# Attention hops of a graph network: weights, their transposes and the sums moved one or two pipeline steps later

### What is the reference?

```python
for _ in range(N_HOPS):            # 3
    h = agg[head]; t = agg[tail]   # head, tail: the edges' ends
    left = h @ q_w
    right = jnp.tanh(rel * t @ k_w)            # rel = edge_emb[edge_type]
    att = jnp.sum(left * right, axis=1)
    seg_max = jax.ops.segment_max(att, head, num_segments=n)
    e = jnp.exp(att - seg_max[head])
    seg_sum = jax.ops.segment_sum(e, head, num_segments=n)
    msg = (e / seg_sum[head])[:, None] * rel * t
    summed = jax.ops.segment_sum(msg, head, num_segments=n)
    agg = summed / jnp.maximum(cnt, 1.0)[:, None]
    agg = agg / jnp.maximum(jnp.linalg.norm(agg, axis=1, keepdims=True), 1e-12)
    out = out + agg + entity_emb
```

### What was edited?

The exponentials that make the weights move from lag 3 to lag 4, and from the end of ScalarE's step to its beginning. The weights' transpose moves from lag 4 to 5, its copy out of PSUM likewise, the matmuls of the sums from 4 to 6, the addition into `acc` from 5 to 7. On TensorE the product with `k_w` now comes ahead of the weights' transpose. `rt` becomes a ring of eight groups, `att` and `fade` rings of four; a wait for the exponentials moves from the scan to before the minimum. The hop's loops are unrolled eight steps instead of four. To make room, small tensors are placed in ones that are no longer in use.

```diff
+HOP_UNROLL = 8
-                rt = tensor(ctx, f"rt{hop}", [P, UNROLL, GROUP, WIDE])
+                rt = tensor(ctx, f"rt{hop}", [P, HOP_UNROLL, GROUP, WIDE])
-                att = tensor(ctx, f"att{hop}", [P, 2, GROUP, P])
+                att = tensor(ctx, f"att{hop}", [P, UNROLL, GROUP, P])
...
 # VectorE
-                    if s.live(5):
-                        q = load_sections(s, mybir.EngineType.DVE, at_wide, (z.sections - 1) * WIDE, 5)
-                        s.wait_ge((s_acc, done(5)), (s_fade, done(5)), (s_taken, lambda i: GROUP * (i - 5)))
+                    if s.live(7):
+                        q = load_sections(s, mybir.EngineType.DVE, at_wide, (z.sections - 1) * WIDE, 7)
+                        s.wait_ge((s_acc, done(7)), (s_fade, done(7)), (s_taken, lambda i: GROUP * (i - 7)))
...
                     if s.live(3):
-                        s.wait_ge((s_att, done(3)), apart=True)
+                        s.wait_ge((s_exp, done(3 + UNROLL, GROUP)), (s_att, done(3)), apart=True)
                     least_of(0)
...
-                        s.wait_ge((s_min, done(3, GROUP)), (s_exp, done(3 + UNROLL, GROUP)))
+                        s.wait_ge((s_min, done(3, GROUP)))
                         e.tensor_tensor_scan(low[:, g4, 1:GROUP + 1], parted[:, cols], tile_low[:, g2, :], low[:, g4, 0:1], ALU.add, ALU.min)\
...
 # TensorE, after the products with window (lag 3)
-                    if s.live(4):
-                        g2 = s.slot(4, 2)
-                        s.wait_ge((s_exp, done(4, GROUP)), (s_ets, done(5)))
+                    if s.live(2):
+                        s.wait_ge((s_rts, done(2)), (s_th, done(3)))
+                        e.matmul(bank[b_kw][:, :], k_sb[:, :], rtt[:, s.slot(2, 2), :], start=True, stop=True).then_inc(s_kw.h, 1)
+                    if s.live(5):
+                        g2 = s.slot(5, 2)
+                        s.wait_ge((s_exp, done(5, GROUP)), (s_ets, done(6)))
                         for t in range(GROUP):
                             mm = e.transpose(bank[b_et][:, t * P:t * P + P], weight[:, g2, t, :], ident[:, :])
                         mm.then_inc(s_et.h, 1)
-                    if s.live(2):
-                        s.wait_ge((s_rts, done(2)), (s_th, done(3)))
-                        e.matmul(bank[b_kw][:, :], k_sb[:, :], rtt[:, s.slot(2, 2), :], start=True, stop=True).then_inc(s_kw.h, 1)
...
-                    if s.live(4):
-                        s.wait_ge((s_ets, done(4)), (s_taken, done(5, GROUP)))
+                    if s.live(6):
+                        s.wait_ge((s_ets, done(6)), (s_taken, done(7, GROUP)))
...
 # ScalarE
                     if s.live(4):
-                        s.wait_ge((s_et, done(4)), (s_acc, done(6)))
-                        e.activation(weight_t[:, s.slot(4, 2), :, :].rearrange("p t d -> p (t d)"), bank[b_et][:, :], ACT.Copy).then_inc(s_ets.h, 1)
+                        g2, g4 = s.slot(4, 2), s.slot(4, UNROLL)
+                        s.wait_ge((s_low, done(4)), (s_et, done(6)))
+                        for t in range(GROUP):
+                            e.activation(weight[:, g2, t, :], att[:, g4, t, :], ACT.Exp, scale=-1.0, bias=low[:, g4, t + 1:t + 2]).then_inc(s_exp.h, 1)
+                        s.wait_ge((s_fall, done(4)), (s_taken, done(4 + UNROLL, GROUP)))
+                        e.activation(fade[:, g4, :], fall[:, g2, :], ACT.Exp).then_inc(s_fade.h, 1)
                     if s.live(2):
                         s.wait_ge((s_kw, done(2)), (s_att, done(4)))
                         e.activation(right[:, s.slot(2, 2), :], bank[b_kw][:, :], ACT.Tanh).then_inc(s_th.h, 1)
+                    if s.live(5):
+                        s.wait_ge((s_et, done(5)), (s_acc, done(7)))
+                        e.activation(weight_t[:, s.slot(5, 2), :, :].rearrange("p t d -> p (t d)"), bank[b_et][:, :], ACT.Copy).then_inc(s_ets.h, 1)
...
-                deep = 8
+                deep = 9
-                        pipeline(e, f"he{hop}", tensor_hop, z.slot_groups, deep, (UNROLL, GROUP * UNROLL, 16 * GROUP))
+                        pipeline(e, f"he{hop}", tensor_hop, z.slot_groups, deep, HOP_RATES, HOP_UNROLL)
```

More of the change, by code:

```diff
@@ L22 @@
 BATCH = 2
+HOP_RATES = tuple(HOP_UNROLL * n for n in (1, 2, GROUP, 2 * GROUP, 4 * GROUP))
 WIDE = P + 1
@@ L1658, in gnn_two_layers @@
                 mask = tensor(ctx, f"mask{hop}", [P, UNROLL, GROUP, P], BF16)
-                rt = tensor(ctx, f"rt{hop}", [P, UNROLL, GROUP, WIDE])
+                rt = tensor(ctx, f"rt{hop}", [P, HOP_UNROLL, GROUP, WIDE])
                 rtt = tensor(ctx, f"rtt{hop}", [P, 2, BANK])
                 right = tensor(ctx, f"right{hop}", [P, 2, BANK])
-                att = tensor(ctx, f"att{hop}", [P, 2, GROUP, P])
[L1663 to L1666, removed]
+                att = tensor(ctx, f"att{hop}", [P, UNROLL, GROUP, P])
+                tile_low = below[:, 0:8].rearrange("p (g t) -> p g t", t=GROUP)
+                low = below[:, 8:28].rearrange("p (g t) -> p g t", t=GROUP + 1)
+                fall = below[:, 32:40].rearrange("p (g t) -> p g t", t=GROUP)
+                fade = below[:, 64:80].rearrange("p (g t) -> p g t", t=GROUP)
                 weight = tensor(ctx, f"weight{hop}", [P, 2, GROUP, P])
                 weight_t = tensor(ctx, f"weight_t{hop}", [P, 2, GROUP, P])
-                turned = tensor(ctx, f"turned{hop}", [P, 2, BANK])
-                norm = tensor(ctx, f"norm{hop}", [P, z.sections])
-                scale = tensor(ctx, f"scale{hop}", [P, z.sections])
+                turned = weight[:, :, :, :].rearrange("p b t d -> p b (t d)")
+                norm = column[:, 0:z.sections]
+                scale = column[:, 64:64 + z.sections]
                 square = qt[:, :].rearrange("p (t d) -> p t d", d=z.D)
@@ L1699, in update @@
                     def update(t):
-                        if s.live(5):
-                            g2 = s.slot(5, 2)
+                        if s.live(7):
+                            g4 = s.slot(7, UNROLL)
                             if t:
-                                s.wait_ge((s_taken, lambda i: GROUP * (i - 5) + t))
+                                s.wait_ge((s_taken, lambda i: GROUP * (i - 7) + t))
                             to = acc[:, bass.ds(q[t], WIDE)]
-                            e.scalar_tensor_tensor(to, to, fade[:, g2, t:t + 1], bank[b_acc + t // 2][:, t % 2 * WIDE:t % 2 * WIDE + WIDE],
+                            e.scalar_tensor_tensor(to, to, fade[:, g4, t:t + 1], bank[b_acc + t // 2][:, t % 2 * WIDE:t % 2 * WIDE + WIDE],
                                                    ALU.mult, ALU.add).then_inc(s_taken.h, 1)
@@ L1710, in least_of @@
                             g2, g4 = s.slot(3, 2), s.slot(3, UNROLL)
-                            e.tensor_tensor_reduce(att[:, g2, t, :], bank[b_att][:, t * P:t * P + P], mask[:, g4, t, :],
+                            e.tensor_tensor_reduce(att[:, g4, t, :], bank[b_att][:, t * P:t * P + P], mask[:, g4, t, :],
                                                    1.0, START, ALU.add, ALU.min, tile_low[:, g2, t:t + 1]).then_inc(s_min.h, 1)
-                    if s.live(5):
-                        q = load_sections(s, mybir.EngineType.DVE, at_wide, (z.sections - 1) * WIDE, 5)
-                        s.wait_ge((s_acc, done(5)), (s_fade, done(5)), (s_taken, lambda i: GROUP * (i - 5)))
+                    if s.live(7):
+                        q = load_sections(s, mybir.EngineType.DVE, at_wide, (z.sections - 1) * WIDE, 7)
+                        s.wait_ge((s_acc, done(7)), (s_fade, done(7)), (s_taken, lambda i: GROUP * (i - 7)))
                     update(0)
                     if s.live(1):
-                        g4, g8 = s.slot(1, UNROLL), s.slot(1, UNROLL)
+                        g4, g8 = s.slot(1, RING), s.slot(1, HOP_UNROLL)
                         here = (s_rel if first else s_copied, done(1))
                         of = bank[b_rel + s.slot(1, 2)][:, :].rearrange("p (t d) -> p t d", d=z.D)
-                        s.wait_ge(here, (sp_tail[g8], ring_count(1, RING, 16 * GROUP)), (s_acc, done(1 + UNROLL)))
-                        e.tensor_tensor(rt[:, g4, :, 0:z.D], of, tails[:, g8, :, :], ALU.mult).then_inc(s_rt.h, 1)
+                        s.wait_ge(here, (sp_tail[g4], ring_count(1, RING, 16 * GROUP)), (s_acc, done(1 + HOP_UNROLL)))
+                        e.tensor_tensor(rt[:, g8, :, 0:z.D], of, tails[:, g4, :, :], ALU.mult).then_inc(s_rt.h, 1)
                     update(1)
                     if s.live(3):
-                        s.wait_ge((s_att, done(3)), apart=True)
+                        s.wait_ge((s_exp, done(3 + UNROLL, GROUP)), (s_att, done(3)), apart=True)
                     least_of(0)
@@ L1784, in tensor_hop @@
                         for t in range(GROUP):
-                            mm = e.transpose(bank[b_rtt][:, t * P:t * P + P], rt[:, s.slot(1, UNROLL), t, 0:z.D], ident[:, :])
```

(15 more changed lines are left out.)

### Where does the old version spend its time?

How to read it: one execution, slowest core, us unless ns; L and a number is a source line. 1 busy time by engine, 2 the same in 40 slices (tenths; PEclk the granted TensorE clock), 3 DMA queues, 4 the chain that set the end, 5 groups by cost and what they waited for, 6 DMA issues and landing times. The chain is left out here.

```text
span 9324.8 us, 250646 instructions
## 1 busy us (share of the span) xinstructions
PE 7186.5 (77%) x47197; PEld 5390.7 (58%) x47197; DVE 6303.2 (68%) x27474; ACT 6240.2 (67%) x15912; POOL 6422.5 (69%) x6757
## 2 busy tenths in 40 slices
PE   2566777767679999999996777777776777777774
PEld 1455555555457777777764555555564555555553
DVE  3588888887557777777766666666665666666666
ACT  0278888888746666666655777777774777777773
POOL 4777777775157777777765777777774777777773
PEclk8578787786589999999998999999998999999997
DMA  3111111112057777777785666666665666666664
GB/s 78 53 53 53 53 53 53 54 53 38 13 156 221 220 220 221 222 220 220 220 207 148 185 184 183 185 184 184 184 184 129 184 183 184 184 183 185 184 184 103
DMA packets 1390322, 1399.78 MB, mean 150 GB/s; under 512 B 239371, under 2 KB 1066528, under 8 KB 1389984
## 3 DMA queue, kind: packets, MB, share of 16 engines
q1 hardware_dynamic: 1173246, 951.41, 32.9%
q0 software_dynamic: 216064, 444.28, 20.2%
q10 hardware_dynamic: 876, 2.56, 0.1%
HBM read 888.87 MB, written 183.75 MB: 115 GB/s over the span
## 5 line engine op out<-in xcount | busy, mean ns | idle before, releaser
L611 POOL DMA_INDIRECT tails<-node_rows,idx x4992 | 4716.2, 945 | 1868.3 <-issue 1439.9
L1705 DVE SCALAR_TENSOR_TENSOR acc<-acc,fade,banks 128x129 f32 x4992 | 1719.5, 344 | 1131.1 <-PE banks L1790 716.4
L1790 PE MATMUL banks<-rt,weight_t 128*128 128x129 f32 x9984 | 1412.8, 284 | 766.9 <-DVE acc L1705 752.6
L611 POOL DMA_INDIRECT l_rows<-in_x_dram,l_idx x1664 | 1592.2, 957 | 531.0 <-issue 505.6
L1790 PEld LDWEIGHTS banks<-rt,weight_t 128*128 128x128 f32 x9984 | 1212.6, 191 | 1020.7 <-issue 1009.7
L1798 ACT ACTIVATE weight_t<-banks 128x512 f32<-128x512 f32 x1248 | 745.5, 597 | 1487.4 <-PE banks L1777 1233.0
L1818 ACT ACTIVATE weight<-att,low 128x128 f32<-128x128 f32 x4992 | 1591.5, 396 | 20.9 <-DVE low L1741 20.0
L1723 DVE TENSOR_TENSOR rt<-banks,tails 128x512 f32<-128x512 f32 x1248 | 862.0, 691 | 791.2 <-DMA tails<-node_rows,idx 679.2
L1770 PE MATMUL banks<-right,window 128*128 128x128 f32 x9984 | 1372.4, 281 | 0.6 <-issue 0.5
L1711 DVE CUSTOM_DVE_ANT_0 att<-banks,mask 128x128 f32<-128x128 f32 x4992 | 1236.3, 285 | 94.4 <-PE banks L1770 88.4
L1781 PE MATMUL banks<-rtt,k_sb 128*128 128x512 f32 x2496 | 1292.6, 600 | 1.4 <-ACT rtt L1805 1.4
(11 more groups left out here) (300 smaller groups left out, 9367.4 us busy)
## 6 DMA issues: line engine op xcount, KB each, us to landing
window<-qt SPq DMA_DIRECT2D x4992, 64.0 KB
rel<-rel_kept SPq DMA_DIRECT2D x832, 256.0 KB
rows_in<-tile_rows SPq DMA_DIRECT2D x416, 256.0 KB
rel_kept<-rel SPq DMA_DIRECT2D x416, 256.0 KB
mask<-mask_kept SPq DMA_DIRECT2D x832, 128.0 KB
tails<-node_rows,idx POOLq DMA_INDIRECT x4992
mask_kept<-mask SPq DMA_DIRECT2D x416, 128.0 KB
l_rows<-in_x_dram,l_idx POOLq DMA_INDIRECT x1664
```

The source lines that it names most:

```text
L611: e.indirect_dma_start(out=rows[:, g, t % GROUP, :], out_offset=None, in_=of, in_offset=bass.IndirectOffsetOnAxis(ap=idx[:, b, t:t + 1], a ...
L1705: e.scalar_tensor_tensor(to, to, fade[:, g2, t:t + 1], bank[b_acc + t // 2][:, t % 2 * WIDE:t % 2 * WIDE + WIDE], ALU.mult, ALU.add).then_ ...
L1790: mm = e.matmul(bank[b_acc + t // 2][:, t % 2 * WIDE:t % 2 * WIDE + WIDE], weight_t[:, s.slot(4, 2), t, :], rt[:, s.slot(4, UNROLL), t, :] ...
```

### How fast was the old version?

| | before |
|---|---|
| median of 3 runs | 9,327.65 us |
| the profiled execution, its span | 9,326.64 us, 9,324.8 us |
| mean granted TensorE clock | 0.906 |
| PE (TensorE) busy | 7,186.5 us, 77% |
| DVE (VectorE) busy | 6,303.2 us, 68% |
| ACT (ScalarE) busy | 6,240.2 us, 67% |
| POOL (GpSimd) busy | 6,422.5 us, 69% |
| indirect gathers of tails (L611) | 4,992, mean 945 ns |

### What did the forecast say?

TensorE was taken to bound the first hop (about 2,219 us), GpSimd's gathers hops two and three (about 4,126 us, unchanged). With perhaps 5 to 10 us won in the first hop, it expected 9,322 us, between 9,255 and 9,385.

### What happened to the run time?

Run time went up by 1.4%.

The changed kernel takes 9,465.11 us (median of 6 runs, 9,450.03 to 9,474.59) against 9,330.65 us before (6 runs beside it): ratio 1.0143, 95% interval 1.013 to 1.0156.

What follows compares the result with a forecast made beforehand.

Steps and rivals of the forecast that it cites:

- The 4,126 us: Hops two and three: 2 x 416 steps at GpSimd's gather rate of 4.96 us a step, unchanged by the change.
- up to 53 us to win: First hop: TensorE's idle time, 7.2 us in 300, taken over the hop; all that the new order can win.
- perhaps 5 to 10: First hop: gain in us that may be left from one wait fewer between the minimum and the mask.
- half as many loop turns: Hops' loops: a further small gain named beside the saved wait, with no size of its own.
- the way to the other side: First hop: twice-as-long loop bodies stall TensorE on jumping back, some 9,388 us; slower by over 0.2% had chance 0.26.
- The 1.2 us: First hop: supposed stall of TensorE on jumping back, about 1.2 us in each of 50 turns.
- the stated range: Whole kernel: forecast time between 9,255 and 9,385 us.
- No real change: Whole kernel: 9,322 us expected; within 0.2% had chance 0.42, faster by more 0.32, slower by more 0.26.

### Why was the prediction wrong?

**The main cause of the slowdown is that VectorE's doubled loops were loaded anew in every turn.** The change unrolls the hops' loops eight steps instead of four. As the changed kernel came to lie in the instruction memory, the kernel's packets of instructions rose from 85 to 838, five more for each of the 50 turns of a hop, and VectorE stood still for some 4 to 5 us at the turn in the first hop, where TensorE sets the pace. With VectorE's three loops moved to the start of an instruction block (256 instructions), and nothing else touched, the packets fell to 105 and the kernel took 9,309.1 us (0.9987 of the kernel before, interval 0.9977 to 0.9996) instead of 9,465.1. With the loops at slot 100 of the block it had 841 packets and took 9,463.0 us. The later weights, sums and transposes and the new order are not to blame: with VectorE alone back at four steps a turn, and all of them kept, the kernel took 9,323.5 us (0.9987).

The Trainium skill has a rule on this ("Runtime: NRT & Kernel Launch", section "Instruction fetch mechanics"): a taken branch to a target outside the current two-page window of instruction memory forces a fetch before the engine goes on. The trace agrees, with 3.87 us of idle time at the turn of a loop where the longest before was 1.2. The Trainium skill's blocks of 16 KiB (256 instructions) don't explain the two placements: bodies of 346 instructions in the first hop and 299 in the others (as counted in the program) end inside the second block from slot 100, as they do from slot 0, and yet from slot 100 they were loaded again and again. The packets were of 8.2 KB; the measurement decides. Half a block would be 128 instructions (an estimate), and then a body from slot 0 touches three such pieces and one from slot 100 four. That would fit, but no run tests it, and why a body stays or goes remains open.

Point by point:

- *Hops two and three are set by GpSimd's gathers, 4.96 us a step, and keep their time.* Right: 2,088.4 and 2,088.4 us became 2,095.2 and 2,088.2, although VectorE stalled there too, by up to 7.4 and 5.5 us at a time. GpSimd's gathers went on over the stalls. The 4,126 us worked out for the two were 51 too few, since over a whole hop a step took 5.02 us.
- *In the first hop TensorE is the limit and has 7 us of idle time in 300, so there is up to 53 us to win, of which perhaps 5 to 10 will be.* The limit was right and the gain too small. Without the reloads the first hop fell from 2,239.9 to 2,200.0 us (loops at slot 0) and 2,206.0 us (VectorE at four steps), 34 to 40 us. From 2,660 to 4,820 us TensorE's waits for the mask went from 47.1 us to 16.6 with the loops at slot 0, while VectorE's waits for `rows_in` shrank less, from 107.2 to 87.0. So a late load came to matter less. Which part of the change does it was not isolated.
- *Longer loop bodies: the forecast books only a small gain, half as many loop turns; as the way to the other side, if each of the first hop's 50 turns stalled TensorE by 1.2 us, the time would be 9,388 us.* This is the step that failed. The cost of a body of eight steps stood at nothing in the forecast, without evidence: that the loops of the kernel before ran without reloads (85 instruction packets in all) showed only that four steps fit. The other way was the one that came, at more than twice the size: the first hop of the changed kernel is 127.5 us longer than with its loops at slot 0, 2.5 us for each of 50 turns (at slot 100, 154.6 us or 3.1). The 1.2 us had no row behind it and was laid on TensorE; it was VectorE that stood still, and of a stall of 3.87 us 2.2 reached TensorE (1.17 us before the transposes of `rt`, 1.05 before the sums). Even that way's 9,388 us lay beyond the end of the stated range, 9,385.
- *No real change is the likeliest.* For everything but the reloads it was nearly right: 9,322 predicted, 9,309 to 9,333 measured in the three kernels without them (loops at slot 0, VectorE at four steps, or the loops' closing branch named ahead of time). That is partly luck, since the larger gain in the first hop was lost again elsewhere: with the loops at slot 0 the rest of the span, outside the hops, took 2,936.2 us instead of 2,908.1.

The stalls hid a gain in robustness. In the kernel before, unrolled eight steps on VectorE alone, the reloads fell on hops two and three and cost about 50 us in each; in the changed kernel as many reloads cost 7 us and nothing there. The order before had GpSimd waiting after each stall, by up to 1.7 us, for indices that ScalarE copies once VectorE's `rt` is done (235 gathers in 300 us instead of 242); the changed one had not (241, longest wait 0.3 us). Which of the later stages, rings and order gives this was not isolated.

The other 27 us, between the hops and at the ends, were not pursued. With the loops at slot 0 the two gaps between hops were 81.6 and 82.4 us, against 73.7 and 77.0 before; so most of that belongs to something other than the reloads. With VectorE alone at four steps the gaps were 73.3 and 82.9 us; the cause is open.

### What carries over to other kernels?

Unrolling a loop further is not free of risk even where no engine is short of time: compare the instruction queue's packet count on the page before and after, and look for gaps of several microseconds put down to "issue" that recur once a turn. Here a small count went with loops that stay resident, and one that grew with the number of turns with loops that did not. Then place that loop's head, name its branch ahead of time, or halve that engine's loop alone; here each of the three gave the whole loss back, and the first costs nothing in the loop. Read the count again after placing: slot 100 was as bad as no placing.

### What was not expected of the hardware?

- Naming the loop's closing branch ahead of time did away with the loads altogether (103 packets instead of 838), where it was thought to make them only earlier. Why is not shown.
- A body of eight steps was loaded once in the first hop of one kernel (9 packets) and in every turn in the first hop of another (259), with the same operations on VectorE in each step. Any edit ahead of a loop can therefore make it slower or faster.
- Where a stall left TensorE without work for 4.89 us (second hop of the changed kernel), the granted clock fell to half, the 1.2 GHz level, and was back at 2.4 GHz some 6 us after TensorE had gone on. The matmuls after that wait, then windows of 2 us and a last one of 4:

```profile
5514.40 1.11 PE L1787 MATMUL banks<-ident,rt 128*128 128x128 f32 x4 [4.89 <-DVE rt L1725]
```

```profile
5510.00:5512.00 2.00, 0.00 (x0) 0.00 (x0) 0.00 (x0) 0.19 (x1) 1.39 (x3) 1.00 0.84 254
5512.00:5514.00 2.00, 0.00 (x0) 0.00 (x0) 0.60 (x2) 0.00 (x0) 1.70 (x2) 1.00 0.40 106
5514.00:5516.00 2.00, 1.11 (x4) 0.71 (x4) 2.00 (x13) 0.66 (x2) 1.39 (x3) 0.58 0.13 37
5516.00:5518.00 2.00, 1.89 (x9) 1.92 (x10) 0.49 (x4) 1.92 (x7) 1.61 (x2) 0.50 0.63 184
5518.00:5520.00 2.00, 2.00 (x10) 2.00 (x10) 1.21 (x3) 0.00 (x0) 1.48 (x2) 0.50 0.72 215
5520.00:5522.00 2.00, 2.00 (x9) 0.97 (x9) 1.88 (x14) 0.54 (x2) 1.39 (x3) 0.72 0.35 92
5522.00:5526.00 4.00, 3.82 (x29) 3.05 (x27) 2.82 (x15) 3.82 (x12) 3.08 (x4) 1.00 0.73 208
```

In hops two and three the granted clock was 0.91 and 0.94, against 1.00 and 0.99 before; over the whole kernel it was 0.872 instead of 0.906, and with the loops at slot 0 it was 0.903. It cost little here, since GpSimd sets the pace of those hops (6.8 us and nothing); in the first hop, where TensorE does, the clock was 0.99 in both kernels.
